# Queries ahead of the keys, three-part queries in 96 rows, and per-head sums in a decoder layer's cross-attention

## The diff under test

The queries' block runs ahead of the keys' block and issues the loads of `Wkv`, `bkv` and the first four steps of the context. It works on two tiles at a time, multiplies the rounded queries by their step and splits the product into three bfloat16 parts, as the keys are. `Q3T` and `K` hold 96 rows of six products (parts 0-0, 0-1, 0-2, 1-0, 1-1, 2-0) in place of 48 rows padded with zeros to 128, so a head's keys come in three loads of 48, 32 and 16 rows, and the first head's load stands at the end of the keys' block. The exponential has no scale any more. The values' step goes through TensorE in place of GpSimd's reduction; VectorE multiplies them in pieces into int16, and ScalarE copies each piece to bfloat16. The zeroing of `K` and `Q3T` is gone. Sums and outputs of the attention are kept for the eight tiles of a head and read out once per head.

```diff
+Q_PART = (0, 0, 0, 1, 1, 2)
+Q_ROWS = len(Q_PART) * HD
...
+def load_contexts(sp, cx, cx_in, dram, first, end):
+    ctx_rows = dram["ctx"].rearrange("b s d -> (b s) d")
+    for i in range(first, end):
+        source = ctx_rows[i * PAIR * P:(i + 1) * PAIR * P, :].rearrange("(c p) d -> p c d", p=P)
+        sp.dma_start(cx[i % CX_RING][:], source).then_inc(cx_in[i % CX_RING], 16)
...
             sp.dma_start(bq[:], dram["bq"].partition_broadcast(P)).then_inc(w_in, 16)
+            sp.dma_start(wkv[:], dram["Wkv"].rearrange("(k p) n -> p k n", p=P)).then_inc(wkv_in, 16)
+            sp.dma_start(bkv[:], dram["bkv"].partition_broadcast(P)).then_inc(wkv_in, 16)
+            load_contexts(sp, cx, cx_in, dram, 0, CX_RING)
...
+                three = parts(i)
+                pool.wait_ge(done, before + 7)
+                nc.gpsimd.tensor_tensor(flat(i), flat(i), s4[i % Q_RING][:].rearrange("p c h -> p (c h)").unsqueeze(2)
+                                        .broadcast_to([P, PAIR * NH, HD]), ALU.mult).then_inc(done, 1)
+                pool.wait_ge(done, before + 9)
+                nc.gpsimd.tensor_tensor(flat(i), flat(i), three[:, :, 0, :], ALU.subtract).then_inc(done, 1)
+                pool.wait_ge(done, before + 11)
+                nc.gpsimd.tensor_tensor(three[:, :, 5, :], flat(i), three[:, :, 3, :], ALU.subtract).then_inc(done, 1)
...
-            for t in range(NT):
-                qt, amt, qit = q[t % 2][:], am[t % 2][:], qi[t % 2]
-                dve.wait_ge(q_full, t + 1)
-                after(nc.vector.tensor_tensor(qt, q_ps[t % 2][:, 0:NH], bq[:].rearrange("p (h d) -> p h d", h=NH), ALU.add))
-                after(nc.vector.tensor_scalar(qt, qt, SCALE, None, ALU.mult))
-                after(nc.vector.tensor_reduce(amt, qt, AX_X, ALU.max, apply_absolute_value=True))
-                scale = sq_all[:, :, t]
-                after(nc.vector.tensor_scalar(scale, amt, 1.0 / 127.0, 1e-8, ALU.mult, ALU.max))
-                after(nc.vector.reciprocal(amt, scale))
-                after(nc.vector.tensor_tensor(qt, qt, amt.unsqueeze(2).broadcast_to([P, NH, HD]), ALU.mult))
-                if t >= 2:
-                    dve.wait_ge(t_full, 2 * (t - 1))
-                for part in range(PARTS):
-                    last = nc.vector.tensor_scalar(qit[:, :, part, :], qt, ROUND, ROUND, ALU.add, ALU.subtract)
-                last.then_inc(qi_ready, 1)
+                reach(dve, done, before)
+                dve.wait_ge(q_full, i + 1)
+                last = nc.vector.tensor_tensor(qq, q_ps[i % 2][:], bq[:].rearrange("p (h d) -> p h d", h=NH).unsqueeze(1)
+                                               .broadcast_to([P, PAIR, NH, HD]), ALU.add)
+                last.then_inc(done, 1)
+                at(1)
+                nc.vector.tensor_reduce(a, qq, AX_X, ALU.max, apply_absolute_value=True).then_inc(done, 1)
+                at(2)
+                nc.vector.tensor_scalar(s, a, 1.0 / 127.0, 1e-8 / SCALE, ALU.mult, ALU.max).then_inc(done, 1)
+                at(3)
+                nc.vector.reciprocal(a, s).then_inc(done, 1)
+                at(4)
+                nc.vector.tensor_tensor(qq, qq, a.unsqueeze(3).broadcast_to([P, PAIR, NH, HD]), ALU.mult).then_inc(done, 1)
+                at(5)
+                nc.vector.tensor_scalar(qq, qq, ROUND, ROUND, ALU.add, ALU.subtract).then_inc(done, 1)
+                nc.vector.tensor_scalar(s, s, SCALE, None, ALU.mult).then_inc(done, 1)
...
+                first, end = ((0, 3), (3, 5))[part]
+                nc.scalar.copy(parts(i)[:, :, first:end, :],
+                               flat(i).unsqueeze(2).broadcast_to([P, PAIR * NH, end - first, HD])).then_inc(done, 1)
...
+            load_head(sp, K0, k_dram, 0, k0_in)
...
-            pe.wait_ge(vred, 2)
+            pe.wait_ge(v_seen, 2 * LAST + 3)
             for kk in range(KD):
-                last = nc.tensor.transpose(sv_ps[:, kk, :], sv[:, kk * P:(kk + 1) * P], ident)
-            last.then_inc(sv_full, 1)
+                last = nc.tensor.transpose(sv_ps[:, kk, :], vmax[:, kk * P:(kk + 1) * P], ident)
+            last.then_inc(vmax_full, 1)
+            pe.wait_ge(sv_step, 3)
+            for kk in range(KD):
+                last = nc.tensor.transpose(sv_ps[:, kk, :], rsv_col[:, kk:kk + 1].broadcast_to([P, P]), ident)
+            last.then_inc(rsv_full, 1)
...
-            act.wait_ge(sv_full, 1)
-            nc.scalar.copy(sv_col[:], sv_ps[:, :, 0]).then_inc(sv_done, 1)
+            for n, (rows, c0, c1) in enumerate(v_pieces()):
+                act.wait_ge(v_whole, n + 1)
+                nc.scalar.copy(Vq[0:rows].rearrange("p h c d -> p c h d")[:, c0:c1],
+                               whole(rows, c0, c1).rearrange("p c (h d) -> p c h d", h=NH))
...
-            dve.wait_ge(vred, 1)
-            nc.vector.tensor_scalar(sv[:], amv[:], 1.0 / 127.0, 1e-8, ALU.mult, ALU.max).then_inc(vred, 1)
-            dve.wait_ge(vred, 2)
-            nc.vector.reciprocal(rsv[:], sv[:]).then_inc(vq_step, 1)
-            dve.wait_ge(vq_step, 1)
-            nc.vector.tensor_tensor(Vf[:, 0:FULL, :], Vf[:, 0:FULL, :], rsv[:].unsqueeze(1).broadcast_to([P, FULL, D]),
-                                    ALU.mult)
-            nc.vector.tensor_tensor(Vf[0:REST, FULL, :], Vf[0:REST, FULL, :], rsv[0:REST], ALU.mult).then_inc(vq_step, 1)
-            dve.wait_ge(vq_step, 2)
-            for r, c0, c1 in ((P, 0, FULL), (REST, FULL, CH)):
-                nc.vector.tensor_scalar(Vq[0:r].rearrange("p h c d -> p c h d")[:, c0:c1],
-                                        Vf[0:r, c0:c1, :].rearrange("p c (h d) -> p c h d", h=NH),
-                                        ROUND, ROUND, ALU.add, ALU.subtract)
+            dve.wait_ge(vmax_full, 1)
+            nc.vector.tensor_reduce(rsv_col[:], sv_ps[:], AX_X, ALU.max).then_inc(sv_step, 1)
+            dve.wait_ge(sv_step, 1)
+            nc.vector.tensor_scalar(sv_col[:], rsv_col[:], 1.0 / 127.0, 1e-8, ALU.mult, ALU.max).then_inc(sv_step, 1)
+            dve.wait_ge(sv_step, 2)
+            nc.vector.reciprocal(rsv_col[:], sv_col[:]).then_inc(sv_step, 1)
+            dve.wait_ge(rsv_full, 1)
+            rsv = sv_ps[:].rearrange("p k d -> p (k d)")
+            for rows, c0, c1 in v_pieces():
+                nc.vector.tensor_tensor(whole(rows, c0, c1), Vf[0:rows, c0:c1, :],
+                                        rsv[0:rows].unsqueeze(1).broadcast_to([rows, c1 - c0, D]), ALU.mult).then_inc(v_whole, 1)
 
...
-            pool.wait_ge(v_seen, 2 * LAST + 3)
-            nc.gpsimd.partition_all_reduce(amv[:], vmax[:], P, bass.bass_isa.ReduceOp.max).then_inc(vred, 1)
-            nc.gpsimd.memset(Q3T[:], 0.0)
...
+def load_head(sp, K, k_dram, h, done):
+    for part in range(PARTS):
+        rows = (PARTS - part) * HD
+        first = Q_PART.index(part) * HD
+        sp.dma_start(K[first:first + rows], k_dram[h * KR:h * KR + rows, :]).then_inc(done, 16)
...
-        K = [sb(f"K{i}", [P, KEYS], BF16) for i in range(2)]
-        ln255 = sb("ln255", [P, 1])
+        K = [K0, sb("K1", [Q_ROWS, KEYS], BF16)]
...
-                load(hh, par)
-
-            for i in range(2):
-                sp.wait_ge(zeros_ready, i + 1)
-                load(i, i)
+                load_head(sp, K[par], k_dram, hh, head_in[par])
+
+            load_head(sp, K[1], k_dram, 1, head_in[1])
...
-                    reach(pe, att_done, at(j, 1, i, 0))
+                    if t == 0:
+                        reach(pe, att_done, which(j, i))
...
-                    last = nc.tensor.matmul(o_ps[:, 0:HD], pT[parity(i)][0:keys, c, :].bitcast(F16),
+                    last = nc.tensor.matmul(o_ps[:, t * HD:(t + 1) * HD], pT[parity(i)][0:keys, c, :].bitcast(F16),
                                             Vq[0:keys, which(j, i), c, :], start=(c == 0), stop=(c == CH - 1))
...
-                    reach(act, sum_ready, at(j, 1, i - 1, 0))
+                    if t == 0:
+                        reach(act, sum_ready, which(j, i) - 1)
...
-                                     ACT.Exp, bias=bias[parity(i)][:, 0:1], scale=sq_all[:, which(j, i), t:t + 1],
-                                     accum_out=sums[parity(i)][:, k:k + 1]).then_inc(e_read, 1)
+                                     ACT.Exp, bias=bias[parity(i)][:, 0:1],
+                                     accum_out=sums[hp][:, t, k:k + 1]).then_inc(e_read, 1)
...
-                nc.vector.scalar_tensor_tensor(bias[parity(i)][:], nmax[parity(i)][:], sq_all[:, which(j, i), t:t + 1], ln255[:],
-                                               ALU.mult, ALU.add).then_inc(bias_ready, 1)
+                nc.vector.tensor_scalar(bias[parity(i)][:], nmax[parity(i)][:], LN255, None, ALU.add).then_inc(bias_ready, 1)
...
+                if t < NT - 1:
+                    return
                 dve.wait_ge(e_read, at(j, GROUPS, i, GROUPS))
-                nc.vector.tensor_reduce(total[:, bass.ds(2 * j + i // NT, 1), t], sums[parity(i)][:], AX_X,
```

(182 more changed lines are left out.)

7 lines of the change are left out of this document (1 added, 6 removed).

## The program it belongs to

```python
q = (x @ Wq + bq).reshape(1, B * N, H, hd)                 # 1024 queries, 16 heads of 16
kv = (cond @ Wkv + bkv).reshape(1, -1, 2, H, hd)           # 6404 keys and values
k, v = (kv[:, :, 0], kv[:, :, 1])
q = jnp.transpose(q * scale, (0, 2, 1, 3))                 # scale = 1 / sqrt(hd)
...
q = _fq_sym(q, axis=-1)      # round(q / s) * s, s = max|q| / 127
k = _fq_sym(k, axis=-1)
v = _fq_sym(v, axis=2)       # its step is taken over all keys
attn = jnp.einsum('bhqd,bhkd->bhqk', q, k)
attn = jax.nn.softmax(attn.astype(jnp.float32), axis=-1)
attn = _fq_unsigned(attn, axis=-1)
out = jnp.einsum('bhqk,bhkd->bhqd', attn, v)
...
return out @ Wp + bp
```

## Where the time went without the edit

| what | before |
|---|---|
| median of 3 runs | 2785.48 us (2784.91 to 2786.55) |
| profiled execution, its span | 2784.14 us, 2782.1 us |
| TensorE, VectorE, ScalarE, GpSimd busy | 2469.2, 2256.0, 1891.9, 675.9 us |
| exponentials (L1929), 896 | 981.5 us |
| maxima (L1954), 1664 | 1004.0 us |
| loads of a head's keys, 16 | 600.4 KB, median 7.1 us from issue to landing |

### Its profile

One profiled execution on the slowest core, in us unless ns is written; L12 is line 12 of the kernel. 1 busy time (PEld: TensorE's weight loads), 2 busy tenths in 40 slices (PEclk: granted clock), 3 DMA queues, 4 the chain that ended last, 5 costly groups with the idle time before them and its releaser, 6 DMA issues. The chain is left out here.

```text
span 2782.1 us, 57272 instructions
## 1 busy us (share of the span) xinstructions
PE 2469.2 (89%) x21359; PEld 1681.3 (60%) x21550; DVE 2256.0 (81%) x4556; ACT 1891.9 (68%) x4303; POOL 675.9 (24%) x964
## 2 busy tenths in 40 slices
PE   5899999999999999997873799999989999999777
PEld 3688888788888888885432344444444444444444
DVE  4577777777777777765988899999999999999766
ACT  4566555556555566542652699999999999999722
POOL 2545544444544445431662000000000000000000
PEclk9999999999999999998986899999999999999889
DMA  2000011111000101101430699999999999999610
GB/s 52 15 22 23 23 24 24 24 22 22 22 18 17 24 21 24 23 9 41 119 89 6 128 201 200 199 201 199 197 192 200 201 195 199 203 201 194 156 50 12
DMA packets 926283, 263.88 MB, mean 95 GB/s; under 512 B 882484, under 2 KB 920120, under 8 KB 925240
## 3 DMA queue, kind: packets, MB, share of 16 engines
q1 hardware_dynamic: 926008, 260.21, 45.7%
HBM read 43.72 MB, written 15.08 MB: 21 GB/s over the span
## 5 line engine op out<-in xcount | busy, mean ns | idle before, releaser
L1954 DVE TENSOR_REDUCE gmax<-a_ps 128x1 f32<-128x512 f32 (+1 forms) x1664 | 1004.0, 662 | 19.7 <-PE a_ps L1851 9.2
L1929 ACT ACTIVATE prob<-e_ps,bias,sq_all 128x1024 int16<-128x1024 f32 (+1 forms) x896 | 981.5, 1096 | 42.4 <-PE e_ps L1861 42.0
L1861 PE MATMUL e_ps<-K,Q3T 128*128 128x512 bf16 (+1 forms) x1601 | 482.2, 373 | 88.6 <-ACT prob L1929 59.2
L1851 PE MATMUL a_ps<-K,Q3T 128*128 128x512 bf16 (+1 forms) x1536 | 510.3, 373 | 14.7 <-DMA K<-k_parts 11.9
L919 DVE SCALAR_TENSOR_TENSOR conv<-raw,cw,conv 128x1024 f32<-128x1024 f32 x192 | 288.5, 1504 | 61.8 <-ACT conv L745 59.8
L1861 PEld LDWEIGHTS e_ps<-K,Q3T 128*128 128x128 bf16 x1664 | 125.9, 97 | 286.8 <-ACT prob L1929 234.7
L1877 PEld LDWEIGHTS o_ps<-Vq,pT 128*128 128x128 f16 (+1 forms) x6528 | 227.0, 96 | 97.7 <-DMA pT<-prob 22.0
L1851 PEld LDWEIGHTS a_ps<-K,Q3T 128*128 128x128 bf16 x1664 | 151.4, 97 | 154.7 <-DVE gmax L1954 37.5
L1877 PE MATMUL o_ps<-Vq,pT 128*128 128x16 bf16 (+1 forms) x6528 | 232.3, 170 | 12.6 <-DMA pT<-prob 11.9
L437 PE MATMUL pj<-xnT,wk 128*128 128x512 f32 x512 | 238.3, 605 | 1.1 <-PEq L75 0.9
L744 ACT COPY raw<-pj 128x512 f32<-128x512 f32 x128 | 74.8, 585 | 212.7 <-PE pj L437 212.7
(11 more groups left out here) (251 smaller groups left out, 4571.5 us busy)
## 6 DMA issues: line engine op xcount, KB each, us to landing
wk<-in_L_attn_W_qkvz SPq DMA_DIRECT2D x16, 768.0 KB, 4.5
K<-k_parts SPq DMA_DIRECT2D x16, 600.4 KB, 7.1
k_parts<-k3T SPq DMA_DIRECT2D x25, 384.0 KB, 4.1
cx<-in_ctx SPq DMA_DIRECT2D x25, 256.0 KB, 4.2
pT<-prob SPq DMA_TRANSPOSE x384, 3.9
wo<-in_L_attn_W_out SPq DMA_DIRECT2D x16, 256.0 KB, 2.7
lane_n_dram<-NT SPq DMA_DIRECT2D x256, 8.0 KB, 1.5
lane_n<-lane_n_dram SPq DMA_DIRECT2D x16, 128.0 KB, 2.0
```

The lines of the kernel that those rows point to most:

```text
L1851: nc.tensor.matmul(a_ps[(i % UNITS + k) % ARING][:, 0:ga(k).stop - ga(k).start], Q3T[:, which(j, i), t * P:(t + 1) * P], K[hp][:, ga(k)], ...
L1861: last = nc.tensor.matmul(e_ps[(i + k) % 2][:, s - lo:e - lo], Q3T[:, which(j, i), t * P:(t + 1) * P], K[hp][:, s:e], start=True, stop=True)
L1929: nc.scalar.activation(prob[parity(i)][:, ge(k)], e_ps[(i + k) % 2][:, 0:ge(k).stop - ge(k).start], ACT.Exp, bias=bias[parity(i)][:, 0:1], ...
L1954: nc.vector.tensor_reduce(gmax[parity(i)][:, k:k + 1], a_ps[(i % UNITS + k) % ARING][:, 0:ga(k).stop - ga(k).start], AX_X, ALU.max).then_i ...
```

## Timing with the edit

Run time went up by 16.2%.

The changed kernel takes 3236.72 us (median of four runs, 3215.22 to 3261.46) against 2785.19 us before: a ratio of 1.1624 (95% interval 1.153 to 1.1717), 452 us slower. The profiled execution took 3215.22 us, its span is 3213.4 us.

A forecast was written before the change was run, and what follows sets the result against it. It took VectorE to pace the attention and engines waiting in single file to bound the stretch ahead of it: 2785.5 - 30 (stretch) - 14 (attention) = about 2742 us, 8 times in 10 between 2712 and 2770 us.

The forecast's parts named there:

- VectorE sets the pace: Attention: VectorE busy 97.5%, ScalarE 95.7%; one readout and sum per head takes about 33 of 39.9 us from VectorE.
- The prediction's term for the attention: Attention: about half of VectorE's 33 us counted as gain, 14 us, capped by ScalarE's idle 4.3%.
- the doubled loads of keys: Attention: loads stand among the transposes on a DMA share of 1.02; 615 KB more per head, priced only in the rival.
- its rival: Attention: DMA engines, not VectorE, pace it; some 49 us over 16 heads, about 2804 us; slower by over 0.2%: 0.07.
- the stretch ahead of the attention: Keys' last step to first maximum: 23 us gained, 7 more from zeroing K and first load, together about 30.
- The wait for GpSimd's reduction: First 48 us after the keys' work: VectorE's wait of 11.6 us goes.
- the 13.8 us scale: First 48 us after the keys' work: a scale of 256 columns beside GpSimd's zeroing, 13.8 us, goes.
- ScalarE's own work stays: Attention: ScalarE's work is unchanged, and its idle 4.3% caps the gain.

## Afterwards

### Why the prediction was wrong

**The main cause is TensorE's clock, and what lets it stay down is the height of the matmuls: 96 rows in place of 128.** The change took the zero rows out of the queries and keys. The attention then ran at a granted clock of 0.50 for most of its length, 499.2 of 500 us busy at 1.2 GHz, and a tile of 128 queries took about 12.8 us there (102 us per head of eight) in place of about 8.3. With nothing but 32 zero rows put back, the kernel fell from 3237 to 2828 us. With nothing but 32 rows taken from the kernel before, it rose from 2780 us to between 2817 and 3116. Neither live data nor loads explain that: the first run kept both as changed, the second both as before. Before the first fall the engine stands still, behind a load of keys: 5.90 us in the changed kernel, 2.95 us when each head's three loads are sent behind three different tiles. Over 128 rows, with the zero rows back, the clock returned within 8 us at all 16 falls between 1600 and 2600 us; over 96 rows a fall in the attention lasted between 78 and over 1,400 us, with TensorE busy nearly all the time. In the changed kernel the clock came back at 2236 us and fell again at 2264, after a wait of only 0.77 us. Why the height matters is not shown, and it is no bar to full clock: over 96 rows the clock rose at the start of the attention, some 16 us after the first matmul, and in the kernel before with 32 rows taken it held for the first 480 us.

The Trainium skill, "TensorE: Matmul & The Clock Gate", Part 1, says that the gate follows how busy the engine has lately been. The fall after a standstill agrees; the half clock at 499.2 of 500 us busy does not, and the measurement decides: busy time alone does not describe it.

**The step that failed: "VectorE sets the pace" of the attention.** The prediction took the busy shares of before, 97.5% for VectorE and 95.7% for ScalarE, and said nothing of TensorE, whose 453.65 of 500 us at full clock it so left as they were. It named the change from 128 to 96 rows nowhere, and no rival held the clock. At half clock the same matmuls fill 499 of 500 us and VectorE drops to 341. The prediction's term for the attention was 14 us less; the attention, from the first maximum to the last exponential, went from 1077 to 1542 us.

**A second term was missing: the transposes.** They became slower through an address. Two small tiles vanished ahead of the exponentials (`prob`) and their transposes (`pT`), and these tiles came to start 32 bytes below a multiple of 256. A transpose then lands in 4.9 us, not 3.9. An unused tile of 32 bytes that restores the multiple took the kernel with its zero rows back from 2828 to 2770 us; the same tile put into the kernel before, where it breaks the multiple, took that from 2780 to 2819. The Trainium skill, "DMA: Bandwidth & Descriptors", section "How a descriptor splits into AXI transactions", says that a descriptor which does not start at a multiple of 256 bytes begins its first transaction at the multiple below and pays for the bytes that it does not use; the trace agrees in direction, 115.3% of the queues' time with the tiles beside the multiple for fewer bytes than 99.5% before. The same page's section "DMA Transpose (X-bar)" asks for a start at 32 bytes only, which both addresses meet.

**A third term was put at nothing: the doubled loads of keys.** The prediction named them beside the attention's gain, gave them no price there, and priced them only in its rival, where paced DMA engines add 49 us and the kernel takes 2804. With the zero rows and the address restored the kernel takes 2770 us against the forecast 2742, and the trace shows the loads at about that price: the attention took 1099 us, 22 more than before. In 14 of the 16 heads the tile behind a load took 178 us together, 123 before; all other tiles together gained 32 us, more than the 14 forecast. So the rival's price was near, but it was set off by faster tiles and was not the main cause of the 452 us. No run changed the loads of that kernel: their share is read from where the waits stand, not shown by taking them away.

**Right was the stretch ahead of the attention.** The forecast was 30 us; the first maximum came 37.5 us earlier, 34 after the 3.3 us that the stage before it gave. The wait for GpSimd's reduction and the 13.8 us scale went, as summed.

**"ScalarE's own work stays" was wrong, to the good.** An exponential over 128x1024 took 1188 ns with the per-row scale (before) and 1098 ns without it at the same clock, with the zero rows and the address restored:

```profile
L1929 ACT ACTIVATE prob<-e_ps,bias,sq_all 128x1024 int16<-128x1024 f32 x766 | 909.3, 1188 | 42.4 <-PE e_ps L1861 42.0 <-DVE total L1971 0.2
```

```profile
L2028 ACT ACTIVATE prob<-e_ps,bias 128x1024 int16<-128x1024 f32 x764 | 838.2, 1098 | 132.1 <-PE e_ps L1957 131.8
```

That is 90 ns, on 768 of them some 69 us of ScalarE's time. The Trainium skill, "ScalarE: Activation LUTs", section "What ACT_TABLE_LOAD costs", says that each operand given as a pointer per partition adds about 93 ns; the traces agree. It could not show at half clock: there ScalarE idled 440 us for scores.

### What to carry to other kernels

When a change alters the height of a matmul, not only its columns, look at the granted clock first, and try the old height with zeros; here zero rows that compute nothing were worth 400 us. A busy share of 90% counts as spare only at the clock at which it was measured: at half of it the same engine is the bottleneck. Transfers that grow need a price of their own even where another engine seems to set the pace: here they cost some 55 us. And where a small tile is added or removed, look at where the tiles behind it start, if DMA transposes read and write them.

### What the runs showed of the hardware that was not expected

- TensorE, over 96 rows, can stay at 1.2 GHz through 1,400 us nearly without a gap, after a standstill of 2.95 us; over 128 rows it returns to 2.4 GHz within 8 us after one of 6 us. It is not always so: other falls over 96 rows lasted 78 to 630 us, and one kernel over 96 rows ran its first 480 us at full clock. A matmul of 512 columns for the maxima has a mean of 622 ns at half clock; at full clock it has 381 ns over 128 rows and 380 over 96.
- A DMA transpose of 16 chunks lands in 3.9 us with its tiles at multiples of 256 bytes and in 4.9 us with them 32 bytes beside, whichever side: 39 us on the kernel before with its 384 transposes.
